# Attention steps laid out by an estimate of TensorE time, and the first 512 tokens of the selected attention done as masked whole products

### What does this kernel compute?

```python
# L0 attention: 16 heads of 16 + 64 rotary, over all earlier keys
scores = (einsum('bhtd,bhsd->bhts', q, k) + einsum('bhtd,bsd->bhts', qr, kr)) * scale
attn = softmax(where(causal, scores, -inf))
out = einsum('bhts,bhsd->bhtd', attn, v) @ Wo
# L1 attention: index, then select (16 heads of 128, one key head)
I = einsum('bth,bhts->bts', iw, relu(einsum('bthd,bsd->bhts', qi, ki)))
vals, idx = top_k(where(causal, I, NEG), 32)
k_sel, v_sel = k[idx], v[idx]
scores = where(valid, einsum('bthd,btkd->bhtk', q, k_sel) * hd ** -0.5, NEG)
o = einsum('bhtk,btkd->bthd', softmax(scores), v_sel)
out = o.reshape(B, S, H * hd) @ wo
```

### What does the change do?

Attention. An estimated TensorE time for each step replaces the counts; H is laid at least 4.0 us of estimated TensorE time after its P, M 1.6 us after its H, R 1.2 us after X. Two score pieces of M lie in neighbouring banks and VectorE reduces them with one instruction. The denominators go by DMA into a small tile, are inverted there and go back by DMA before F spreads them. Late key projections (K, second half) move to another unit.
Select. In the index stage tiles 0 to 3 (512 tokens) leave a mask of the chosen keys instead of their numbers. In select these tiles are 44 batches of whole products (all keys up to the tile, the mask added by a matmul), laid between 48 gather batches. The probabilities are transposed two batches later instead of one, three batches of gather buffers stand instead of four, the output projection reads a tile of another layout and is done for a tile at once, and the loop over chunks is unrolled.

```diff
-        TAIL = 4
+        PE_US = {"S": 0.96, "A": 1.1, "K": 0.94, "P": 1.41, "X": 0.0, "R": 0.2, "F": 0.9, "G": 1.5}
+        LAG_H, LAG_M, LAG_R, LEAD = 4.0, 1.6, 1.2, 5.0
...
+            order = [("P", u, 0, 0), ("P", u, 1, 0)]
             if u % NCH == 0:
-                yield "K", u, 0, 0
-                yield "K", u, 1, 0
-            yield "P", u, 0, 0
-            yield "P", u, 1, 0
+                order = [("K", u, 0, 0), ("K", u, 1, 0)] + order + [("K", u, 2, 0), ("K", u, 3, 0)]
+            elif u % NCH == 1:
+                order += [("K", u - 1, h, 1) for h in range(GH)]
             for h in range(GH):
-                yield "H", u, h, 0
-                for r in range(CT):
-                    yield "M", u, h, r
-                    if r == 0 and h + 2 < GH:
-                        if u % NCH == 0:
-                            yield "K", u, h + 2, 0
-                        yield "P", u, h + 2, 0
-            yield "X", u, 0, 0
-            yield "R", u, 0, 0
+                order.append(("H", u, h, 0))
+                if h + 2 < GH:
+                    order.append(("P", u, h + 2, 0))
+                order += [("M", u, h, r) for r in range(CT)]
+            return order + [("X", u, 0, 0), ("R", u, 0, 0)]
...
+                if j == 1 + (c >= 1) and u >= 1:
+                    yield "E", u - 1, 0, 0
+                if j == 2 + (c >= 1) and u >= 1:
                     yield "F", u - 1, 0, 0
-                if j == 5 and c >= 1:
+                if j == 3 + (c >= 1) and u >= 1:
+                    yield "N", u - 1, 0, 0
...
+        def blend(one, two, begin):
+            every = sum(pe_us(x) for x in one) + 1e-6
+            over = max(sum(pe_us(x) for x in two[begin:]) - LEAD, 1.0)
+            clock, spent, passed_us, at, done = 0.0, 0.0, 0.0, {}, 0
+            for k, step in enumerate(two):
+                while k >= begin and done < len(one) and spent * over <= passed_us * every:
+                    x = one[done]
+                    after = {"H": (("P", x[1], x[2], 0), LAG_H), "M": (("H", x[1], x[2], 0), LAG_M),
+                             "R": (("X", x[1], 0, 0), LAG_R)}.get(x[0])
+                    if after and clock < at[after[0]] + after[1]:
+                        break
+                    yield x
+                    clock += pe_us(x)
+                    spent += pe_us(x)
+                    at[x] = clock
+                    done += 1
+                yield step
+                clock += pe_us(step)
+                if k >= begin:
+                    passed_us += pe_us(step)
+            yield from one[done:]
...
+                begin = two.index(("S", u, CT * 2, 0)) if u % NCH == NCH - 1 else 0
+                yield from blend(prepare(u + 1) if u + 1 < NU else [], two, begin)
...
+            for k_ in range({"K": 2, "P": 3, "M": u_ % NCH // 2 + 1, "R": 1, "F": 1, "G": 2}.get(kind_, 0)):
+                key_ = kind_, u_, h_, r_, k_
+                wide_ = 2 if kind_ == "M" and 2 * k_ + 1 <= u_ % NCH else 1
+                if at_bank + wide_ > RING or (wide_ == 2 and at_bank % 2):
+                    at_bank = (at_bank + 1) % RING
+                PIECE[key_], BANK[key_] = pieces, at_bank
+                ROOM[key_] = max(user[at_bank:at_bank + wide_])
                 pieces += 1
+                for b_ in range(at_bank, at_bank + wide_):
+                    user[b_] = pieces
+                at_bank = (at_bank + wide_) % RING
...
+                    for k in range(c // 2 + 1):
+                        v.wait_ge(a_full, PIECE[kind, u, h, r, k] + 1)
+                        b = BANK[kind, u, h, r, k]
+                        end = min(2 * CH, (CT * c + r + 1) * P - 2 * CH * k)
+                        o = ps[:, b:b + 2, :].rearrange("p b s -> p (b s)") if end > CH else ps[:, b, :]
+                        v.tensor_reduce(mp[:, CT * h + r, k:k + 1], o[:, 0:end], AX_X, ALU.max).then_inc(a_free, 1)
...
-                    v.reciprocal(o, o).then_inc(a_rc, 1)
-                    v.wait_ge(a_rc, u + 1)
                     v.tensor_tensor(Osb[:], Osb[:], o, ALU.mult).then_inc(a_free, 1)
+                elif kind == "E":
+                    v.wait_ge(a_dn, 16 * (u + 1))
+                    if u >= 1:
+                        v.wait_ge(a_rd, 16 * u)
+                    v.reciprocal(rdr, rdn).then_inc(a_rc, 1)
+                elif kind == "N":
...
+                if kind == "D":
+                    if u == 0:
+                        sp.wait_ge(a_ms, 4)
+                    sp.wait_ge(a_oe, u + 1)
+                    sp.wait_ge(a_rc, u)
+                    sp.dma_start(rdn, Osb[HD::2 * HD, :].rearrange("h (i t) -> h i t", t=GH * CT)).then_inc(a_dn, 16)
+                if kind == "E":
+                    sp.wait_ge(a_rc, u + 1)
+                    if u >= 1:
+                        sp.wait_ge(a_full, PIECE["F", u - 1, 0, 0, 0] + 1)
+                    sp.dma_start(Rsb[HD::2 * HD, :].rearrange("h (i t) -> h i t", t=GH * CT), rdr).then_inc(a_rd, 16)
...
+                if t < DENSE:
+                    rnd = k // 2
+                    if k == DENSE_STEPS - 2:
+                        i = v.tensor_scalar(marks(t), scores, TAKEN, None, ALU.is_equal)
+                    elif k == DENSE_STEPS - 1:
+                        own = marks(t)[:, t * P:W]
+                        i = v.scalar_tensor_tensor(out=own, in0=imask[:], scalar=0.0, in1=own, op0=ALU.is_ge, op1=ALU.mult)
+                    elif k % 2 == 0:
+                        i = v.max(v8[:, rnd % 2, :], scores)
+                    else:
+                        i = v.match_replace(scores, v8[:, rnd % 2, :], scores, TAKEN)
+                elif k % 3 == 0:
...
+        LAG = 2
+        RB = 3
...
+        GATHERED = [("G", t_, b_) for t_ in range(DENSE, TILES) for b_ in range(TB)]
+        WHOLE = []
+        for t_ in range(DENSE):
+            heads_ = CH // P // (t_ + 1)
+            WHOLE += [("D", t_, h_, heads_) for h_ in range(0, NHQ, heads_)]
+        BATCHES = []
+        for g_, batch_ in enumerate(GATHERED):
+            BATCHES += [batch_] + WHOLE[len(WHOLE) * g_ // len(GATHERED):len(WHOLE) * (g_ + 1) // len(GATHERED)]
+        NBAT = len(BATCHES)
...
+            def output(t):
+                kind = 0 if t >= DENSE else 1
+                pe.wait_ge(s_oe, LAST_OF[t] + 1)
+                pe.wait_ge(s_x, OUT_NO[t])
+                for h in range(NHQ):
+                    i = pe.matmul(ps[:, 7, 0:D], oT[:, kind, h, :], swo[:, h, :], start=h == 0, stop=h == NHQ - 1)
+                i.then_inc(s_y, 1)
...
+            for n_ in range(NBAT + LAG + 1):
+                batch = BATCHES[n_] if n_ < NBAT else None
+                old = n_ - LAG
+                if batch and batch[0] == "G":
+                    g = GNUM[batch]
+                    pe.wait_ge(s_g[g % RB], 16 * BG * (g // RB + 1))
+                    pe.wait_ge(s_kte, landed(batch))
+                    for k in range(BG):
+                        i = pe.transpose(ps[:, k // 4, (k % 4) * P:(k % 4 + 1) * P], KV[:, BG * (g % RB) + k, 0:P], ident[:])
+                        if k % 4 == 3:
+                            i.then_inc(s_kt, 1)
+                if 0 <= old < NBAT:
+                    count, wide = groups(BATCHES[old])
+                    pe.wait_ge(s_p, old + 1)
+                    pe.wait_ge(s_pte, old)
+                    for j in range(count * wide // P):
+                        i = pe.transpose(ps[:, 4, j * P:(j + 1) * P], sP[:, old % (LAG + 1), j, :], ident[:])
+                    i.then_inc(s_pt, 1)
+                for pair in PAIRS_AT.get(n_, []):
+                    pe.wait_ge(s_qe, PAIR_NO[pair])
+                    queries(pair, 6)
+                if batch:
+                    pe.wait_ge(s_ex, max(n_ - 1, 0))
+                    if batch[0] == "G":
+                        pe.wait_ge(s_kte, landed(batch) + 2)
+                        pe.wait_ge(s_qe, PAIR_NO["half", batch[1] // 2, HN - 1] + 1)
+                        first = (P * (batch[1] % 2) + batch[2] * GT * BG)
+                        for k in range(BG):
+                            pe.matmul(ps[GR * (k % 2):GR * (k % 2 + 1), 2 + n_ % 2, k // 2 * P:(k // 2 + 1) * P],
+                                      qT[:, batch[1] // 2 % 2, first + k * GT:first + (k + 1) * GT, :].rearrange("p t h -> p (t h)"),
+                                      KT[:, k, :], start=k < 2, stop=False)
+                        pe.matmul(ps[:, 2 + n_ % 2, :], smk[:, 0:P], smk[:, P:P + CH], start=False, stop=True).then_inc(s_s, 1)
                     else:
-                        tile, part = b // TB - 1, b % TB
-                        if part == 0:
-                            pe.wait_ge(s_oe, NB * c + TB * (tile + 1))
-                            pe.wait_ge(s_x, met(CT * c + tile))
-                        for h in range(HY * part, HY * (part + 1)):
```

(152 more changed lines are left out.)

327 lines of the change are left out of this document (119 added, 208 removed).

### Where does the old version spend its time?

The page is one execution under the profiler, slowest core; times in us unless marked ns, Lnnn a source line. Parts: engine busy times, 40 slices in busy tenths (PEclk is TensorE's granted clock), DMA queues, the critical chain, the costliest instruction groups (busy, mean ns, idle before and its releaser), DMA issues. The chain is left out here.

```text
span 3247.8 us, 42536 instructions
## 1 busy us (share of the span) xinstructions
PE 2662.0 (82%) x14762; PEld 2038.9 (63%) x14762; DVE 1793.6 (55%) x3267; ACT 1490.9 (46%) x2917; POOL 1156.1 (36%) x1034
## 2 busy tenths in 40 slices
PE   4957889889888889588597989888868888888688
PEld 4845455455545545476486767667757777777577
DVE  6555764764674674554634698988842222222353
ACT  2425446446435544333222886877743333333232
POOL 1642211211210210145131432433357777777322
PEclk6978899989989989689698999989979999998799
DMA  4241000000000000223101000000033333333200
GB/s 134 82 128 39 7 7 21 15 7 20 16 7 20 16 1 1 86 77 96 66 0 40 1 1 7 1 7 1 7 110 106 106 106 106 105 106 106 77 1 26
DMA packets 69215, 151.45 MB, mean 47 GB/s; under 512 B 14504, under 2 KB 34808, under 8 KB 67744
## 3 DMA queue, kind: packets, MB, share of 16 engines
q0 software_dynamic: 32192, 87.70, 9.0%
q1 hardware_dynamic: 36832, 61.19, 5.6%
HBM read 130.00 MB, written 18.71 MB: 46 GB/s over the span
## 5 line engine op out<-in xcount | busy, mean ns | idle before, releaser
L1986 POOL DMA_INDIRECT KV<-kv_scratch,sidx x512 | 487.2, 952 | 166.4 <-issue 148.4
L1298 ACT ACTIVATE PT<-ps 128x512 f32<-128x512 f32 (+3 forms) x640 | 315.0, 534 | 353.8 <-PE ps L1041 193.6
L1168 DVE TENSOR_REDUCE xn<-ps 128x1 f32<-128x512 f32 (+3 forms) x640 | 345.0, 602 | 109.5 <-PE ps L1021 80.0
L35 PE MATMUL ps<-KIh,qih 128*128 128x512 f32 (+2 forms) x640 | 252.7, 395 | 65.5 <-DVE Isc L1690 38.9
L1329 POOL TENSOR_TENSOR rr<-rb 128x512 f32<-128x512 f32 x64 | 82.2, 1284 | 526.7 <-DVE rb L1160 526.7
L1041 PE MATMUL ps<-qB,KB 128*128 128x512 f32 (+2 forms) x640 | 246.2, 385 | 0.0
L36 PE MATMUL ps<-KIl,qih 128*128 128x512 f32 (+2 forms) x640 | 244.0, 381 | 0.0
L37 PE MATMUL ps<-KIh,qil 128*128 128x512 f32 (+2 forms) x640 | 243.2, 380 | 0.0
L1690 DVE SCALAR_TENSOR_TENSOR Isc<-ps,iws,Isc 128x1024 f32<-128x1024 f32 (+7 forms) x216 | 208.5, 965 | 54.5 <-ACT ps L1604 48.9
L1604 ACT ACTIVATE ps<-ps,iwa 128x1024 f32<-128x1024 f32 (+7 forms) x240 | 198.3, 858 | 64.5 <-PE ps L37 63.3
L35 PEld LDWEIGHTS ps<-KIh,qih 128*128 128x128 f32 x640 | 127.7, 200 | 113.0 <-issue 91.7
(11 more groups left out here) (338 smaller groups left out, 7188.7 us busy)
## 6 DMA issues: line engine op xcount, KB each, us to landing
cs<-in_rope SPq DMA_DIRECT2D x20, 512.0 KB, 4.1
w1raw<-in_w SPq DMA_DIRECT2D x16, 512.0 KB, 4.0
ycomb<-y_rows SPq DMA_DIRECT2D x16, 512.0 KB, 4.9
KV<-kv_scratch,sidx POOLq DMA_INDIRECT x512
w2raw<-in_w SPq DMA_DIRECT2D x16, 256.0 KB, 4.7
xn_rows<-xnr SPq DMA_DIRECT2D x8, 512.0 KB, 3.2
whr<-in_whead SPq DMA_DIRECT2D x16, 256.0 KB, 2.7
wir<-in_wi SPq DMA_DIRECT2D x1, 2176.0 KB, 7.8
```

What stands on the lines that cost most here:

```text
L35: pe.matmul(out, lhs[0], rhs[0], start=start, stop=False)
L1168: v.tensor_reduce(mp[:, CT * h + r, s:s + 1], o[:, 0:end], AX_X, ALU.max).then_inc(a_free, 1)
L1298: s.activation(PT[:, rnd % 2, hh, lo:CH], ps[:, ST_BANKS[e % 3], lo:CH], ACT.Exp, scale=SCALE).then_inc(a_exp, 1)
L1986: g.indirect_dma_start(KV[:, BG * (b % RB) + k, :], None, a["kv_scratch"], bass.IndirectOffsetOnAxis(sidx[:, b // TB % 2, at:at + 1], 0)). ...
```

### How fast was the old version?

| | us |
|---|---|
| time, median of 3 runs | 3253.87 (3244.78 to 3255.79) |
| profiled execution | 3249.66 |
| its span | 3247.8 |
| TensorE matmul busy | 2662.0 (82%) |
| TensorE weight load busy | 2038.9 (63%) |
| VectorE busy | 1793.6 (55%) |
| ScalarE busy | 1490.9 (46%) |
| GpSimd busy | 1156.1 (36%) |
| granted TensorE clock, mean | 0.898 of full |

### What was expected?

TensorE was taken to bound attention, TensorE and the gathers in turn select. From 3254 us, 65 us off for attention and 18 us off for select gave about 3170 us, range 3110 to 3240 us.

### What happened to the run time?

The kernel now needs 4.8% less time.

The changed kernel took 3095.91 us (median of 8 runs, 3087.42 to 3105.0) against 3251.1 us before (8 runs beside them): ratio 0.9523, 95% interval 0.9506 to 0.9541. That is 155 us faster; 84 had been forecast.

What follows compares the result with a forecast made beforehand.

Steps and rivals of the forecast that it cites:

- The denominators' detour by DMA lies off the path: Attention stage: sending the denominators by DMA was taken not to limit the time, so no gain was counted for it.
- Three quarters of the 93 us, about 65: Attention stage: share of TensorE's waits before row-maximum scores and the maximum's transpose expected as gain, about 65 us.
- the two waits named: Attention stage: TensorE waits 79.9 us for the query head's split and 12.9 us for the maximum before its transpose.
- do just that: Attention stage: lags of 4.0, 1.6 and 1.2 us were to lay other TensorE work into the waits.
- The paired banks hold half the ring: Attention stage: one reduction holds half the ring; this and unit seams take back the rest of the 93 us.
- 18 us forecast: Select: net gain from -90 of waits, -83 of fewer batches, +130 of whole batches and +25 of softmax waiting.
- stop being the limit: Select: with 48 gather batches GpSimd needs 490 us instead of 653.6 and no longer limits.
- the 90: Select: TensorE's waits for gathered keys (72.3 us) and probabilities (17.4 us), expected mostly to go.
- the 25 allowed: Select: estimated 25 us in which short whole batches leave TensorE waiting for the softmax chain.
- it was to grow by 47 us: Select: TensorE's work, with 83 us saved by 16 fewer batches and 130 us added by 44 whole batches.
- The products named in the sum: Select: four per-batch products of 331 us, 5.2 us a batch, and whole batches' transposes, masked scores and values, 3 us each.

### Why the prediction had the direction right and the size wrong

The change was faster, as forecast, but by 155 us instead of 84, and the 3095.9 us lie below the range of 3110 to 3240. The main cause of the measured outcome is the attention stage, 103 us of it in the trace (with the attention part of the change alone the kernel took 3145.7 us, 105 less). There two things have about the same weight, the order of steps and the way the output is normalised, and both work by taking away idle time of TensorE: 60.4 us less of it in the loop of steps (149.5 to 89.1), and 41.0 us less busy time on the same matmuls at a higher granted clock. Select gives 38 us more in the trace, index and select together 50 by the medians.

**The attention loop in single steps** (us, each from one trace of a kernel of its own; all but the last with one bank for each row-maximum piece). The same attention traced twice differed by 5 us:

| kernel | loop | clock |
|---|---|---|
| before | 1032.6 | 0.92 |
| new order with its lags alone | 956.0 | 0.95 |
| denominators' detour and new places alone | 966.8 | 0.96 |
| new order, new places, old reciprocal | 901.3 | 0.97 |
| all but the paired banks | 882.8 | 0.99 |
| the change | 931.2 | 0.96 |

Down the rows that build on one another: the order gives 76.6 us (1032.6 - 956.0), the places of the normalising steps 54.7 (956.0 - 901.3), the denominators by DMA 18.5 (901.3 - 882.8), and the paired banks take 48.4 back. The two parts tried alone, 76.6 and 65.8, nearly add up to the 149.8 of both. Each of these figures holds idle time and clock together.

**"The denominators' detour by DMA lies off the path": wrong, and the first step that failed.** The forecast put the detour, and with it the new places of the normalising steps, at nothing. By themselves, with the old order, they took the kernel to 3187.7 us and 65.8 us off the loop. The forecast followed the detour itself and not the queues it passed through. TensorE's wait of 79.9 us before the row-maximum scores is put down to ScalarE's split of the query head, but in this stretch of the kernel before the split came late because ScalarE stood in front of another step (start, length, what, idle before):

```profile
389.99 3.35 DVE L1180 RECIPROCAL ps<-ps 128x512 f32<-128x512 f32 x1
...
393.38 0.69 DVE L1182 TENSOR_TENSOR Osb<-Osb,ps 128x512 f32<-128x512 f32 x1
394.10 0.62 ACT L1307 CAST onh<-Osb 128x512 fp32r<-128x512 f32 x1 [5.38 <-DVE Osb L1182]
394.62 0.61 ACT L1287 CAST qA<-rr 64x512 fp32r<-64x512 f32 x1
...
395.25 0.61 ACT L1288 CAST qB<-rr 64x512 fp32r<-64x512 f32 x1
...
395.92 1.44 PE L1021 MATMUL ps<-XTl,qA 128*128 128x512 f32 x3 [4.24 <-ACT qB L1288]
```

VectorE inverts 512 columns for 3.35 us; ScalarE's next instruction, the copy of the normalised output, waits 5.38 us for the product behind it; the split of the head stands behind that copy; TensorE waits 4.24 us. The Trainium skill (TensorE: Matmul & The Clock Gate, Architectural detail) says that ScalarE and VectorE take their instructions strictly in order; the trace agrees: the split is short (0.61 us) and comes right behind that copy, not before it.

This explains 4 of the 48 waits for the split head, the longest ones (4.2 to 6.4 us, 23.4 of the 79.9 us). The other 44 are at most 2.2 us each; in those looked at (at 431, 467 and 723 us of the trace) the split stood behind exponentials of the attending unit and not behind that copy. With the new order alone the whole wait was 0.2 us. But ScalarE waited for that product 16 times, 71.5 us in all, and its other work came late by it as well: with the detour and the new places alone, TensorE's wait for exponentials fell from 22.3 to 10.2 us. With the new order and the steps in their new places ScalarE's wait was 7.2 us, even with the old reciprocal; with the new order and the old places it was 83.8 us, and TensorE waited 34.0 us for a ring bank behind the reciprocal. That it is ScalarE's copy among the moved steps is read from the traces; it was not moved alone.

**"Three quarters of the 93 us, about 65": near the fall in idle time, in part by luck, and a term was put at nothing.** Three quarters of 93 would be 70. TensorE's idle time in the loop fell by 60.4 us. But of the two waits named, nearly all went, 88.7 of 92.8 us, other waits went with them (8.4 us for the product behind the reciprocal, 14.3 of 22.3 for exponentials), and the paired banks brought 38.6 us of new ones. Beside the idle time the same matmuls took 41.0 us less, since the granted clock rose from 0.92 to 0.96; the forecast has nothing for this. The kernel before, at a seam between units:

```profile
613.12 0.39 PE L1040 MATMUL ps<-qA,XTl 128*128 128x256 f32 x1
613.34 0.28 PE L1041 MATMUL ps<-qB,KB 128*128 128x256 f32 x1
...
616.95 0.58 PE L1040 MATMUL ps<-qA,XTl 128*128 128x256 f32 x1 [3.26 <-ACT PT L1298]
617.33 0.41 PE L1041 MATMUL ps<-qB,KB 128*128 128x256 f32 x1
```

After a wait of 3.26 us the same matmul of 256 columns takes 0.41 us where it took 0.28, and the stretch 616 to 624 us has a mean granted clock of 0.57: most of it at 1.2 GHz, the rest at 2.4. The Trainium skill (TensorE: Matmul & The Clock Gate, HAM oscillation) tells of a kernel whose TensorE is throttled in its waits for DMA and starts each next stretch of matmuls at half rate; the trace here shows the same behind a wait for ScalarE. That the waits are the cause was shown in the kernel before: with an estimated 82 us of matmuls that nobody reads laid into them, nothing else moved, the clock of the loop rose to 0.96 and the time was unchanged (3249.5 us).

**The lags (4.0, 1.6 and 1.2 us between a step and what needs its result) "do just that", namely remove the waits: partly.** With all lags at zero the kernel took 3126.4 us, 30 more than the change, and 29.4 of the 79.9 us of waiting for the split head were back, and 20.9 us of waiting for the maximum. Set against the 76.6 us of the order, the larger part is there without the lags, if the lags are worth as much without the paired banks as with them. Which of the order's other moves gives it (the projections of head h+2 ahead of the scores of head h; the second halves of the key projections, which stay in the same unit's time but now come behind the first two query projections; or cost in time instead of counts) was not tried.

**"The paired banks hold half the ring": the right mechanism, far too small.** Row-maximum scores of two neighbouring banks are reduced at once. The price was to fit, with all seams, into 28 us; it alone costs 44 us by the medians (3052.0 us with one bank a piece, against 3095.9) and 48.4 us of the loop in the traces. 256 fewer reductions saved VectorE, which was not the limit, 7.6 us; TensorE's waits for it rose from 6.1 to 41.0 us.

**Select: direction right, 18 us forecast, 38 measured.** The gathers did stop being the limit and the two waits fell by 71 us of the 90. New waits took back 45 us, more than the 25 allowed: TensorE's idle time fell only from 105.3 to 79.4 us. The most mis-sized term is the work: it was to grow by 47 us, and TensorE's busy time fell by 12.2. The products named in the sum bear it out roughly: the four of a gather batch, the transposes of the whole batches with them, take 264.5 us after (96.8 + 57.8 + 57.1 + 52.8), the whole batches' scores 45.9 and values 47.1, their masks at least 13.3, together 371 us in place of 331. What the sum held constant fell: the output projections from 137.3 to 114.3 us and the query pairs from 247.0 to 233.7, with the granted clock up from 0.90 to 0.94, and the masks of the gather batches from 24.6 to 18.4. Besides, such sums are not time: neighbouring matmuls overlap in the trace, so that before the groups of the stage add up to 739.8 us in 569.7 us of busy time, and after to 738.3 in 557.5. The contiguous layout of the output tile, the other suspect, is not the missing term: with the old layout the kernel took 3103.7 us, 8 more, and select 1.6 us more in the trace. How much each of the two-batch distance and the interleaving gives, and how much of the fall is due to the clock, was not tried.

### What carries over to other kernels?

When an engine is named as the one that came last, look at what stood ahead of its instruction in the same queue: a short copy that waits for a long chain delays all behind it, and laying the copy with its neighbours a step later gave 55 us here. Count how many of the waits it explains, too: here the longest 4 of 48. Expect behind every wait that a change removes something back from the clock: here 41 us on top of 60. It is no fixed rate: with the new order alone it was 19 us on top of 57, with the change without its lags 43 on top of 35. Fewer, larger instructions on an engine with room can cost more than they save if they hold twice the buffers: here one bank a piece, with TensorE as the limit, was 44 us faster.

### What was not expected of the hardware?

Added work was free: 384 more matmuls of 512 columns, laid into the waits of the attention loop in the kernel before, left the time at a ratio of 0.9996, as 56 us fell into idle time and the rest was paid by the clock (0.92 to 0.96). VectorE's reciprocal of 128x512 takes 3.36 us against 0.69 us for a product of the same size; on 128x16 it takes 0.25 us. A reduction over two PSUM banks at once saved little per column: 640 reductions cost 342.7 us, 384 cost 332.1.
